# A fused PixArt layer with one load queue, half-width context keys, rotary sums read from PSUM, a new engine split and order, and identity products ahead of the first projection

## The chip, the cores and the metric

One Trainium2 chip, all 8 cores. Each core computes 4 of the 32 batch items on its own; nothing is exchanged between cores. The metric is the device time in microseconds of the slowest core.

## The reference, cut to what matters

```python
# x (32, 256, 256), noise_emb (32, 1, 256), context (32, 77, 256); 16 heads of 16
def _adaln(x, emb, w, b):
    gb = emb[:, 0, :] @ w.T + b
    gamma, beta = jnp.split(gb, 2, axis=-1)
    return (x - mu) * rsqrt(var + EPS) * (1.0 + gamma[:, None, :]) + beta[:, None, :]

xn = _adaln(x, noise_emb, ln1_w, ln1_b)
q, k, v = jnp.split(xn @ qkv_w.T, 3, axis=-1)
x = x + _attn(_rope(q), _rope(k), v) @ sa_out_w.T            # self attention, 256 x 256 scores per head
xn = _adaln(x, noise_emb, ln2_w, ln2_b)
q = _rope(xn @ q_w.T); k = _rope(context @ k_w.T); v = context @ v_w.T
x = x + _attn(q, k, v) @ ca_out_w.T                          # cross attention, 256 x 77 scores per head
xn = _adaln(x, noise_emb, ln3_w, ln3_b)
return x + (gelu(xn @ ffn_w1.T + ffn_b1) @ ffn_w2.T + ffn_b2)  # DFF = 1024
```

## The kernel before, in words

All arithmetic is float32 or its rounded form `f32r`. A projection keeps float32 accuracy by splitting each operand into a rounded high part and a low part and summing three `f32r` products (`split_product`, L1117): high by high, low by high, high by low. So each weight needs a high copy (ScalarE, `weight_high`, L662) and a low part (`weight_low`, L837 on VectorE, L583 on GpSimd), and each activation too (`split_high`, `split_low`).

Every batch item goes through three sublayers, A (self attention), B (cross attention) and C (feed forward). In A: statistics, `power` (GpSimd), `normalise` (xn, L888 on VectorE, L678 on ScalarE), `norm_transpose` (L1162), `modulate` (L691), the split, then `project` for q, k and `project_values`. `rotate` (L905 to L909) applies the rotary angles on VectorE: the projection in PSUM times cosine goes to `rot_c`, times sine to `rot_s`, and two additions of these two SBUF tensors follow. `rotated_high` and `rotated_low` split the result, and 12 DMAs per item (`spread`, L452, all issued by SyncE) lay high and low parts of q and k into `q_st_A` and `k_st_A`, where one head takes 64 partitions. Then `scores_self` (L1218) multiplies them, `maxima_self` (L951) takes the row maximum of each head from PSUM, `max_transpose`, `max_copy` and the DMA `max_rows` (L505) put the negated maximum into the stacked queries, `shifted_self` (L1246) computes the shifted scores transposed, `exps` (L740) are ScalarE's exponentials, `weighted` (L1282) multiplies by the values, and `output_natural`, `divide`, `output_transpose`, `output_product` and `residual` end the sublayer. B is the same against 77 context keys with 6 stacking DMAs and a clearing one per item (`scores_cross` L1233, `shifted_cross` L1259). C is `hidden` (L1117 on `t_hi_C`), `gelu` (L767), its split and `feed_forward_out` (L1332).

The order of work is written out by hand for every engine at the end of each engine's block, one call after another, with the batch items interleaved. An engine runs its list in that order and waits on semaphores. `BANKS` and `PROBS` say which PSUM bank and which probability buffer each tile takes. Loads are issued in two lists, one on SyncE (L380) and one on ScalarE (L380, L670 is its first table load). Stacked tensors are zeroed on VectorE (L832) and GpSimd (L550 to L565) and then filled by DMA. Three products with zeros (L1099) open TensorE's list.

The cross scores before, per item 8 calls of 2 products, each over all 128 partitions with the two heads' keys side by side in a block-diagonal `k_st_b`:

```python
last = mm(o[:, j * 2 * LCP:(j + 1) * 2 * LCP].rearrange("p (q n) -> p q n", q=2),
          q_st["B"][:, 2 * c + j, t * P:(t + 1) * P],
          k_st_b[:, 2 * c + j, :, bt * LCP:(bt + 1) * LCP], start=True, stop=True)
```

## Time and profile before

| | us |
|---|---|
| median of 3 runs (lowest, highest) | 248.49 (247.42, 248.67) |
| the profiled execution | 248.84 |
| its span, from first to last instruction, slowest core | 246.8 |
| spans of its eight cores | 239.0 to 246.8 |
| TensorE, VectorE, ScalarE, GpSimd busy | 201.3, 160.9, 126.7, 88.7 |
| DMA | 19.95 MB, of them 7.57 MB read from HBM |

A matmul's busy time overlaps that of the next, so a pitch (start to start, or a run of them by its count) says more than the duration of one. A row of a timeline merges neighbours of one kind ("x4"). In a window's row the granted clock 1.00 is 2.4 GHz and 0.50 is 1.2 GHz.

### The profile page before, as it was taken

Reading aid. Unit: us, or ns where it says so; the run is one execution under the profiler, and the core shown is the slowest. Engines: PE = TensorE matmul, PEld = TensorE weight load, DVE = VectorE, ACT = ScalarE, POOL = GpSimd, SP = SyncE. Lnnn points to the kernel's source line nnn. Section 1 sums busy time; section 2 is a strip of 40 time slices with the busy share of each in tenths; the row PEclk is TensorE's granted clock in tenths of the full one; section 3 lists DMA queues with packets and bytes.
Section 4 is the critical chain, followed back from the end, with each engine's and each line's share of the span. In section 5 each row is a group of like instructions: output and inputs, shape, how many; then the busy total and the mean of one; then the engine's idle time right before and its main releaser. Section 6 shows DMA issues by size and latency. Waiting matters only on the chain.

```text
span 246.8 us, 4713 instructions; the slowest of 8 cores (239.0 to 246.8 us)
## 1 busy us (share of the span) xinstructions
PE 201.3 (82%) x1693; PEld 160.9 (65%) x1693; DVE 160.9 (65%) x359; ACT 126.7 (51%) x241; POOL 88.7 (36%) x96
## 2 busy tenths in 40 slices
PE   7125946195699868997989979999999999998995
PEld 2013935184456744667656668667978999798895
DVE  3575763999348971798969976347656675047553
ACT  0205546041574367240788635696898446942240
POOL 7563519757500252002412211034253756243400
PEclk9855786659569995697999995799999999999999
DMA  5999894321400045031350040031000140001101
GB/s 135 296 305 232 234 221 142 104 85 42 136 7 8 0 117 147 0 90 52 105 156 3 10 131 0 8 104 31 7 4 5 30 143 5 3 0 45 41 4 43
DMA packets 16402, 19.95 MB, mean 81 GB/s; under 512 B 1916, under 2 KB 14428, under 8 KB 16092
## 3 DMA queue, kind: packets, MB, share of 16 engines
q1 hardware_dynamic: 14684, 14.80, 21.0%
q10 hardware_dynamic: 1696, 4.85, 7.2%
q8 instruction: 14, 0.23, 0.4%
q14 instruction: 8, 0.07, 0.1%
HBM read 7.57 MB, written 1.05 MB: 35 GB/s over the span
## 4 chain that ended last, share of the span: by engine, by line
PE 45%; DMA 18%; SPq 15%; DVE 13%; issue 3%; ACT 3%; POOL 1%; DVEq 0%; ACTq 0%
PE bank L1117 18%; SPq L452 13%; DMA stage<-in_wck 8%; PE bank L1282 6%; DMA k_st_A<-rot_c_k 6%; PE bank L1332 5%; DVE mx_A L951 5%; PE bank L1218 3%; PE bank L1233 3%; DMA q_st_B<-rot_c_c 3%; SPq L380 2%; PE bank L1259 2%; PE bank L1291 2%; DVE rot_c_q L908 2%; PE bank L1162 2%
## 5 line engine op out<-in xcount | busy, mean ns | idle before, releaser
L740 ACT ACTIVATE probs<-bank 128x512 f32<-128x512 f32 (+1 forms) x96 | 50.3, 604 | 21.5 <-PE bank L1246 16.1
L951 DVE TENSOR_REDUCE mx_A<-bank 128x2 f32<-128x512 f32 x64 | 39.8, 680 | 12.5 <-PE bank L1218 12.3
L767 ACT ACTIVATE h_f<-bank,small_t 128x256 f32<-128x256 f32 x32 | 13.4, 470 | 19.0 <-PE bank L1117 12.1
L1282 PE MATMUL bank<-probs,v_a 128*32 128x256 f32 x256 | 21.0, 454 | 1.9 <-ACT probs L740 1.9
L583 POOL TENSOR_TENSOR w_lo<-stage,w_hi 128x512 fp32r<-128x512 f32 (+1 forms) x8 | 17.2, 2161 | 14.2 <-ACT w_hi L662 14.2
L629 POOL TENSOR_TENSOR h_lo<-h_f,h_hi 128x512 fp32r<-128x512 f32 x12 | 15.5, 1288 | 16.9 <-DVE h_hi L1019 16.9
L1246 PE MATMUL bank<-q_st_A,k_st_A 64*128 64x256 f32 x128 | 16.5, 368 | 4.2 <-DMA q_st_A<-m_rows_t 2.8
L1218 PE MATMUL bank<-k_st_A,q_st_A 64*128 64x256 f32 x128 | 15.6, 342 | 4.5 <-DMA k_st_A<-rot_c_k 2.6
L1117 PE MATMUL bank<-t_hi_C,w_hi 128*128 128x256 f32 x64 | 18.9, 295 | 0.4 <-DVE t_lo_C L899 0.4
L1332 PE MATMUL bank<-w_hi,h_hi 128*128 128x256 f32 x64 | 18.6, 290 | 0.0
L1162 PE MATMUL bank<-ident,xn 128*128 128x128 f32 x48 | 9.4, 328 | 11.3 <-DVE xn L888 11.3
L1246 PEld LDWEIGHTS bank<-q_st_A,k_st_A 64*128 64x128 f32 x128 | 11.6, 234 | 10.7 <-issue 5.4
L1332 PE MATMUL bank<-w_hi,h_lo 128*128 128x256 f32 x64 | 18.1, 282 | 0.0
L1332 PE MATMUL bank<-w_lo,h_hi 128*128 128x256 f32 x64 | 18.1, 282 | 0.0
L1117 PE MATMUL bank<-t_lo_C,w_hi 128*128 128x256 f32 x64 | 18.1, 282 | 0.0
L1117 PE MATMUL bank<-t_hi_C,w_lo 128*128 128x256 f32 x64 | 18.1, 282 | 0.0
L1218 PEld LDWEIGHTS bank<-k_st_A,q_st_A 64*128 64x128 f32 x128 | 10.5, 208 | 10.9 <-issue 4.7
L960 DVE TENSOR_REDUCE mx_B<-bank 128x4 f32<-128x308 f32 x32 | 13.4, 470 | 5.5 <-PE bank L1233 5.5
L1019 DVE CAST h_hi<-h_f 128x512 fp32r<-128x512 f32 x16 | 8.2, 510 | 13.3 <-ACT h_f L767 13.3
L1162 PEld LDWEIGHTS bank<-ident,xn 128*128 128x128 f32 x48 | 6.4, 167 | 14.0 <-issue 11.8
L1117 PE MATMUL bank<-t_hi_A,w_hi 128*128 128x256 f32 x32 | 11.8, 370 | 3.6 <-DVE t_lo_A L899 2.6
L608 POOL TENSOR_TENSOR t_lo_A<-t_f_A,t_hi_A 128x512 fp32r<-128x512 f32 x3 | 3.8, 1265 | 28.9 <-DVE t_hi_A L894 28.9
(171 smaller groups left out, 559.3 us busy)
## 6 DMA issues: line engine op xcount, KB each, us to landing
stage<-in_w ACTq DMA_DIRECT2D x2, 1024.0 KB, 21.6
q_st_A<-rot_h_q SPq DMA_DIRECT2D x16, 128.0 KB, 2.3
k_st_A<-rot_h_k SPq DMA_DIRECT2D x16, 128.0 KB, 2.3
q_st_B<-rot_h_c SPq DMA_DIRECT2D x16, 128.0 KB
lnw_s<-in_lnw ACTq DMA_DIRECT2D x3, 512.0 KB, 9.7
q_st_A<-rot_c_q SPq DMA_DIRECT2D x8, 128.0 KB, 2.4
k_st_A<-rot_c_k SPq DMA_DIRECT2D x8, 128.0 KB, 2.9
q_st_B<-rot_c_c SPq DMA_DIRECT2D x8, 128.0 KB
```

What stands on the lines that cost most here:

```text
L452: sp.dma_start(dst[slot:P:BLK, :, :].bitcast(f32), src).then_inc(signal, 16)
L583: g.tensor_tensor(w_lo[:, columns(name)], stage[:, columns(name)], w_hi[:, columns(name)].bitcast(f32), ALU.subtract).then_inc(w_lo_ready[ ...
L629: g.tensor_tensor(h_lo[:, r], h_f[:, r], h_hi[:, r].bitcast(f32), ALU.subtract)\
L740: s_.activation(probs[0:rows, PROBS[f"{s}{k}"][bt], :], bank(f"{s}shift{k}", bt)[0:rows, :], ACT.Exp, scale=SCALE).then_inc(p_done[s].sem, 1)
L767: s_.activation(h_f[:, ring(bt, k), j, :], bank(f"F{k}", bt)[:, j * L:(j + 1) * L], ACT.Gelu, bias=b1_t[:, 2 * k + j:2 * k + j + 1]).then_ ...
L951: v.reduce_max(mx["A"][:, t, par, pair:pair + 2], bank(f"Ascore{k}", bt).rearrange("p (a n) -> p a n", a=2), AX.X).then_inc(mx_done["A"].s ...
L1117: last = mm(out_, l, r, start=(k == 0), stop=(k == n - 1))
L1162: last = tr(o[:, c * L + t * P:c * L + (t + 1) * P], xn[:, t, c * P:(c + 1) * P], ident[:])
L1218: last = mm(o[par][:, j * L:(j + 1) * L], q_st[f"A{bt % 2}"][r, 2 * c + j, t * P:(t + 1) * P], k_st[bt % 2][r, 2 * c + j, :], start=True, ...
L1246: last = mm(o[par][:, t * L:(t + 1) * L], k_st[bt % 2][r, pair, t * P:(t + 1) * P], q_st[f"A{bt % 2}"][r, pair, :], start=True, stop=True)
L1282: last = mm(o[VW * j:VW * (j + 1), :], l, r, start=(t == 0), stop=(s == "B" or t == NT - 1))
L1332: last = mm(o[t][:, 0:D], h_, w__[:, 2 * k + j, :], start=(k == 0 and j == 0 and n == 0), stop=(k == NF // 2 - 1 and j == 1 and n == 2))
```

## The change

It rewrites the lists of all engines, the tables `BANKS` and `PROBS`, and these parts:

1. Loads. SyncE alone issues what the front needs, in order of need: x(0), small, norm weight 0, wq, wk, rope, wv, context, wck, wcv, x(1), norm weight 1, wsa. ScalarE issues the rest (wcq, norm weight 2, x(2), wca, w1, bias, w2, x(3)) only once wsa has landed (`hold_loads`) and after its work for item 0.
2. Zero fills. GpSimd makes none of the large ones. ScalarE writes `q_st_A0`, half of `k_st_b`, `q_st_B`, `q_st_A1` and `k_st_A1` ahead of its first other work; VectorE writes `k_st_A0` and the other half. `k_st_b` has half its former width.
3. Rotary sums. The sine product is written back into its PSUM bank and the two sums read it there; `rot_s` is gone.
4. Cross scores. Each head's product runs in its own 64 partitions: 4 calls of 8 products of 128 x 78, 32 per item. The context keys need 6 stacking DMAs, not 12.
5. Stacking. The 12 DMAs per item of A (6 of B) are dealt out between SyncE and ScalarE.
6. Engine split. w1 and w2 are rounded in four pieces; some `weight_high`, `rotated_high`, `max_copy`, `output_high`, `values_self` go to VectorE, some `split_high` and `gelu_high` to ScalarE; GpSimd takes more low parts of the front and fewer of the feed forward.
7. Identity products. `keep_warm` multiplies the identity by itself into a free bank: 24 times between `norm_product_turn(0)` and `project(0, "q")`, 9 more in four places up to the last scores of item 0.
8. Order. On TensorE `scores_self(1, 0..3)` now stand ahead of `shifted_self(0, 0)`, and `scores_self(2, 0)` behind the last shifted scores of item 1; the exponentials of item 0 stay ahead of `modulate(2, "A")` on ScalarE, which stays ahead of the projections of item 2.

```diff
-            kx_s, kx_c = sbe("kx_s", [P, 2, LCA]), sbe("kx_c", [P, 2, LCA])
+            kx_c = sbe("kx_c", [P, 2, LCA])
...
-        k_st_b = sb("k_st_b", [P, NPAIR, 2, LCA], f32r)
+        k_st_b = sb("k_st_b", [P, NPAIR, LCA], f32r)
...
-            load_input(0); load_small(); load_weight("q"); load_weight("k"); load_weight("v"); load_input(1)
...
+            load_input(0); load_small(); load_norm_weight(0); load_weight("q"); load_weight("k"); load_rope()
+            load_weight("v"); load_context(); load_weight("ck"); load_weight("cv"); load_input(1)
+            load_norm_weight(1); load_weight("sa"); clear_rows(0, "A"); ones_rows(0); clear_rows(0, "B")
+            ones_rows(1); clear_rows(1, "A"); ones_rows(2); stack_queries_high(0, "A", "q", 1)
+            stack_queries_low(0, "A", "q", 0); stack_keys_high(0, 0); stack_keys_low(0, 0)
...
+            def clear(stack, signal):
+                act.wait_ge(warm_zeros, 1)
+                s_.activation(stack.rearrange("p a n -> p (a n)"),
+                              probs[:, 0, 0:1].to_broadcast([P, stack.shape[1] * stack.shape[2]]), ACT.Copy).then_inc(signal, 1)
...
+            zero_queries("A0"); zero_context_keys(1); zero_queries("B"); zero_queries("A1"); zero_keys(1)
+            norm_product_copy(0); modulate(0, "A"); weight_high("k", 0); weight_high("v", 0); context_high()
+            weight_high("ck", 0); weight_high("cv", 0); rotated_high(0, "q"); stack_queries_high(0, "A", "q", 0)
+            rotated_high(0, "k"); stack_keys_high(0, 1); stack_queries_low(0, "A", "q", 1); stack_keys_low(0, 1)
+            values_cross(0); values_cross(1); values_cross(2); normalise(1, "A"); values_cross(3); hold_loads("sa")
+            load_weight("cq"); modulate(1, "A"); split_high(1, "A"); load_norm_weight(2); load_input(2)
...
-                v.tensor_tensor(sin_out, src, sinv.to_broadcast([P, 2, width]), ALU.mult).then_inc(sin_signal, 1)
+                v.tensor_tensor(src, src, sinv, ALU.mult).then_inc(sin_signal, 1)
                 dve.wait_ge(*sin_value)
-                v.tensor_tensor(cos_out[:, 0, :], cos_out[:, 0, :], sin_out[:, 1, :], ALU.subtract).then_inc(rot_signal, 1)
+                v.tensor_tensor(out[:, 0, :], out[:, 0, :], src[:, 1, :], ALU.subtract).then_inc(rot_signal, 1)
...
+            for k in range(10):
+                maxima_self(0, k)
+            rotate(1, "q"); rotate(1, "k")
+            for k in range(10, 16):
                 maxima_self(0, k)
...
+            def keep_warm(k, n):
+                if k == 0:
+                    pe.wait_ge(ident_ready, 1)
+                o = fill(f"Gwarm{k}", 0)
+                for _ in range(n):
+                    last = mm(o[:, 0:P], ident[:], ident[:], start=True, stop=True)
...
-                o = fill(f"Bscore{k}", bt)
...
+                o = [fill(f"Bscore{2 * c + par}", bt) for par in range(2)]
+                for t in range(NT):
+                    for j in range(2):
+                        for par in range(2):
+                            r, at = slice(SROW * par, SROW * (par + 1)), (2 * t + j) * LCP
+                            last = mm(o[par][:, at:at + LCP], q_st["B"][r, 2 * c + j, t * P:(t + 1) * P],
+                                      k_st_b[r, 2 * c + j, bt * LCP:(bt + 1) * LCP], start=True, stop=True)
...
+            norm_product(0); norm_transpose(0, "A"); norm_product_turn(0); keep_warm(0, 24); project(0, "q")
+            project(0, "k"); project_values(0); project_context_keys(0); project_context_keys(1); norm_product(1)
```

## Rows read from the trace of the kernel before

**Rows 1.** Spans of the cores: span, mean granted clock.
```profile
core 2: 246.8 us, clock 0.861
die 0 (median of its cores): 242.2 us, clock 0.883
```

**Rows 2.** Windows: length; busy PE, PEld, DVE, ACT, POOL; granted clock; DMA share, GB/s.
```profile
17.00:28.00 11.00, 7.76 (x45) 6.71 (x46) 5.70 (x17) 4.42 (x9) 4.31 (x5) 0.50 0.99 246
...
98.00:128.00 30.00, 26.21 (x220) 20.33 (x220) 25.49 (x55) 14.26 (x29) 4.23 (x4) 0.86 0.28 82
128.00:160.00 32.00, 29.58 (x268) 22.42 (x272) 23.17 (x54) 19.95 (x40) 5.20 (x7) 0.84 0.11 30
160.00:200.00 40.00, 39.24 (x391) 33.30 (x381) 24.83 (x75) 30.72 (x58) 16.98 (x18) 1.00 0.14 41
```

**Rows 3.** Timeline of core 2, start to 28 us: start, duration, engine, line.
```profile
1.45 5.49 PE L1099 MATMUL bank<-rot_s 128*128 128x512 f32 x6 [1.45 <-DVE rot_s L829]
...
10.02 4.37 POOL L558 MEMSET k_st_b<- 128x1248 f32 x4
10.12 6.91 DVE L888 TENSOR_SCALAR xn<-xr,mv_A,rstd_A 128x256 f32<-128x256 f32 x2 [0.66 <-POOL nmr_A L603]
...
19.33 0.28 ACT L670 ACTIVATE gb_t<-bank 128x128 f32<-128x128 f32 x1 [10.30 <-PE bank L1143]
...
22.78 0.58 PE L1117 MATMUL bank<-t_hi_A,w_hi 128*128 128x256 f32 x1 [2.58 <-DVE t_lo_A L899]
...
25.82 0.69 DVE L905 TENSOR_TENSOR rot_c_q<-bank,rope_t 128x512 f32<-128x512 f32 x1 [1.27 <-PE bank L1117]
...
27.48 0.42 DVE L909 TENSOR_TENSOR rot_c_q<-rot_c_q,rot_s 128x256 f32<-128x256 f32 x1
```

**Rows 4.** Timeline of core 2, stacking and scores of item 0.
```profile
29.33 2.53 SPq L452 DMA_DIRECT2D q_st_A<-rot_h_q  x4
...
39.00 1.90 ACT L662 ACTIVATE w_hi<-stage 128x2048 fp32r<-128x2048 f32 x1
...
42.10 5.74 POOL L583 TENSOR_TENSOR w_lo<-stage,w_hi 128x512 fp32r<-128x512 f32 x2
42.68 0.77 PEld L1218 LDWEIGHTS bank<-k_st_A,q_st_A 64*128 64x128 f32 x12 [1.37 <-DMA k_st_A<-rot_c_k]
...
44.04 4.08 DVE L908 TENSOR_TENSOR rot_c_q<-rot_c_q,rot_s 128x256 f32<-128x256 f32 x1
...
48.38 7.48 DVE L951 TENSOR_REDUCE mx_A<-bank 128x2 f32<-128x512 f32 x12
```

**Rows 5.** The chain that ended last, in order of time: start, duration.
```profile
36.41 6.23 DMA k_st_A<-rot_c_k
...
98.31 1.22 PE bank L1218 x4
...
128.42 0.55 PE bank L1218 x4
...
232.44 6.02 PE bank L1117 x48
```

**Rows 6.** Timeline of core 2: first shifted scores; runs of TensorE products.
```profile
63.29 2.37 PE L1246 MATMUL bank<-q_st_A,k_st_A 64*128 64x256 f32 x16 [2.81 <-DMA q_st_A<-m_rows_t]
...
200.94 2.02 PE L1233 MATMUL bank<-k_st_b,q_st_B 128*128 128x156 f32 x16 [0.40 <-DMA q_st_B<-rot_c_c]
...
209.23 0.69 PE L1259 MATMUL bank<-q_st_B,k_st_b 64*77 64x256 f32 x8
209.85 0.38 PE L1332 MATMUL bank<-w_hi,h_hi 128*128 128x256 f32 x1
```

**Rows 7.** The page's DMA issues: size, median us from issue to landing.
```profile
q_st_A<-rot_h_q SPq DMA_DIRECT2D x16, 128.0 KB, 2.3
```

**Rows 8.** Waits of SyncE's queue: total, times, longest.
```profile
SPq L452 <- ACT rot_h_q L724: 20.3, 4, 10.3
SPq L452 <- ACT rot_h_c L724: 14.2, 3, 10.6
```

More of the change, by code:

```diff
@@ new lines @@
+    "AoT": (0, 3, 3, 0),
+    "Aon0": (3, 5, 4, 4),
+    "Aon1": (0, 0, 0, 6),
+    "Aout": (3, 4, 5, 1),
+    "Apv0": (7, 5, 2, 3),
+    "Apv1": (2, 6, 2, 1),
+    "Ascore0": (5, 5, 5, 3),
+    "Ascore1": (2, 2, 1, 1),
+    "Ascore2": (1, 4, 0, 6),
+    "Ascore3": (3, 6, 4, 0),
+    "Ascore4": (7, 1, 2, 3),
+    "Ascore5": (4, 0, 5, 5),
+    "Ascore6": (5, 7, 0, 4),
+    "Ascore7": (2, 3, 7, 7),
+    "Ascore8": (1, 4, 4, 6),
+    "Ascore9": (6, 6, 3, 1),
+    "Ascore10": (3, 3, 5, 0),
+    "Ascore11": (7, 1, 0, 3),
@@ new lines @@
+    "Ashift13": (5, 2, 5, 3),
+    "Ashift14": (3, 7, 4, 4),
+    "Ashift15": (0, 3, 7, 0),
+    "BlnT": (2, 7, 2, 5),
+    "BmT": (1, 6, 1, 0),
+    "BoT": (1, 6, 3, 6),
+    "Bon0": (6, 1, 1, 5),
+    "Bon1": (2, 7, 6, 1),
+    "Bout": (7, 4, 3, 0),
+    "Bpv0": (5, 3, 3, 6),
+    "Bpv1": (1, 5, 4, 0),
+    "Bscore0": (3, 5, 7, 1),
+    "Bscore1": (7, 7, 2, 6),
+    "Bscore2": (1, 0, 0, 5),
+    "Bscore3": (6, 5, 4, 2),
+    "Bscore4": (0, 4, 6, 0),
+    "Bscore5": (5, 0, 5, 7),
+    "Bscore6": (4, 6, 2, 3),
@@ new lines @@
+    "Bscore7": (3, 7, 0, 4),
+    "Bshift0": (5, 2, 1, 5),
+    "Bshift1": (2, 3, 6, 1),
+    "Bshift2": (6, 0, 5, 6),
+    "Bshift3": (2, 1, 3, 0),
+    "Bshift4": (4, 5, 4, 2),
+    "Bshift5": (1, 7, 1, 7),
+    "Bshift6": (6, 2, 6, 5),
+    "Bshift7": (2, 4, 5, 1),
+    "ClnT": (7, 7, 7, 3),
+    "F0": (6, 5, 4, 4),
+    "F1": (3, 2, 7, 0),
+    "F2": (4, 7, 5, 7),
+    "F3": (3, 4, 1, 5),
+    "Fout0": (2, 2, 6, 1),
+    "Fout1": (0, 3, 2, 3),
+    "Gctk0": (6, 0, 0, 0),
+    "Gctk1": (7, 0, 0, 0),
@@ L527, in _ @@
+            store(3, 1)
             sp.wait_ge(*out_stored.at(B - 1))
@@ new lines, in _ @@
+            normalise(0, "C"); outputs(3, "A", 1); modulate(0, "C")
+            for k in range(7):
+                exps(1, "B", k)
+            stack_queries_high(2, "B", "c", 0); stack_queries_low(2, "B", "c", 1); exps(1, "B", 7)
+            outputs(1, "B", 0); gelu(0, 0); outputs(1, "B", 1); gelu_high(0, 0); gelu(0, 1); gelu_high(0, 1)
+            normalise(3, "B"); gelu(0, 2); gelu_high(0, 2); modulate(3, "B"); gelu(0, 3); gelu_high(0, 3)
+            for k in range(8):
+                exps(2, "B", k)
@@ L823, in _ @@
+            gelu(2, 1); gelu(2, 2); normalise(3, "C"); gelu(2, 3); modulate(3, "C")
             for k in range(4):
@@ new lines, in _ @@
+            normalise(3, "A")
+            for k in range(16):
+                maxima_self(2, k)
+            negate(2, "A"); divide(1, "A", 0); divide(1, "A", 1); rotate(0, "c"); rotated_high(0, "c")
+            rotate(3, "q"); output_low(1, "A"); rotate(3, "k"); rotated_high(3, "k"); residual(1, "A")
+            for k in range(8):
+                maxima_cross(0, k)
+            negate(0, "B"); statistics(1, "B"); maxima_self(3, 0); maxima_self(3, 1); variance(1, "B")
+            for k in range(2, 12):
@@ new lines, in _ @@
+            for k in range(4, 8):
+                maxima_cross(1, k)
+            negate(1, "B"); variance(0, "C"); max_copy(1, "B"); rotate(2, "c"); rotated_high(2, "c")
+            divide(3, "A", 0); divide(3, "A", 1); split_high(0, "C"); split_low(0, "C"); output_high(3, "A")
+            output_low(3, "A"); residual(3, "A"); statistics(3, "B"); maxima_cross(2, 0); variance(3, "B")
+            maxima_cross(2, 1); maxima_cross(2, 2); maxima_cross(2, 3); divide(1, "B", 0)
+            for k in range(4, 8):
+                maxima_cross(2, k)
@@ L1104, in weights @@
                 if bt == 0:
-                    engine = "dve" if name in LOWS["dve"] else "pool"
-                    pe.wait_ge(w_lo_ready[engine], LOWS[engine].index(name) + 1)
+                    for engine, low in LOWS.items():
+                        done = [k + 1 for k, (n, _) in enumerate(low) if n == name]
+                        if done:
+                            pe.wait_ge(w_lo_ready[engine], done[-1])
             def fill(name, bt):
```

812 lines of the change are left out of this document (392 added, 420 removed).

## The prediction

> **What bounds the kernel now.** I read the spans of the cores first, then the windows, then the chain that ended last, then the timeline at the places the chain names. All eight cores do the same work; the slowest takes 246.8 us, the median of its die 242.2 [rows 1]. The profiled execution took 248.84 us, so 2.0 us lie outside the span; it is 0.35 us above the median of 248.49. The sum below is made against 248.84.
>
> The windows divide the span in two. From 160 us on TensorE is full: 39.2 of 40 us busy at granted clock 1.00 [rows 2]. There only TensorE's own work counts. Ahead of 128 us it is not: between 98 and 128 us it is busy 26.2 of 30 us at 0.86, and VectorE is busy 25.5 [rows 2]. So the span is a path up to the scores of item 3 at 128.4 us, and 118.4 us of mostly full TensorE behind them [rows 5]. The path has four marks: the first projection at 22.8 us, scores of item 0 at 42.7, shifted scores of item 0 at 63.3, scores of item 2 at 98.3 [rows 3 to 6]. I ask how far each mark moves, and then what TensorE's work behind the last one gains or loses.
>
> **First projection and scores of item 0.** Before, normalising item 0 took 6.91 us for two instructions that lie exactly beside GpSimd's zero fill of `k_st_b` (4.37 us) and the next one; only then came the transposes, the norm product and its copy at 19.3 us, and 3.45 us after that copy's start the first projection [rows 3]. Afterwards GpSimd has no large fill, so that stall goes, 5 to 6 us. What is late next is ScalarE: five fills stand ahead of the same copy. A 2048-element copy took 1.90 us [rows 4]; four of them and one of 1248 elements (in proportion 1.2) are 8.8 us. They can start at 1.4 us, with TensorE's first products [rows 3], so the copy comes at 10.3 us or somewhat later (ScalarE's first table load has no price in these rows) and the projection could start near 14. The loads cover this: 246 GB/s [rows 2] bring the 1.6 MB up to the rope table within some 9 us.
>
> Ahead of it stand 24 identity products. Six records of 512 columns took 5.49 us, three calls, so one call of 512 columns takes 1.8 us, and one of 128 columns a fourth, 0.43 us, at that clock [rows 3]. 24 calls take 10 us at it, 5 us at twice the rate, so they outlast the gap of 3 us between the turned norm product and the projection by 2 to 7 us. I take somewhat over 3, since TensorE has just worked: projection at 17.4, 5.4 earlier than before (range 15 to 21). The gain is the clock: the 12 products of q ran at 0.50 and took 3.04 us to the rotation's start; 48 in the last stage took 6.02, 1.5 us per dozen [rows 2, 3, 5]. Of the three projections q and k count, 2 x 1.5 = 3.1 us; I take 2.7 (bounds 0, if the clock does not rise, and 3.1).
>
> Rotation costs 2.1 us from first to last [rows 3] and the same after. The 12 stacking DMAs start at 29.33, the last is issued by 36.41 and lands 6.2 us later, 13.3 us in all [rows 4, 5]; 0.59 us per issue. With two queues the six issues of each take 3.5 us, and the landing falls toward the median of 2.3 us [rows 7], since ScalarE's loads start only behind these stacks. I take 8 us instead of 13.3. Sum: 5.4 (start) + 2.7 (clock) + 5.3 (stacks) = 13.4 earlier, scores of item 0 at 29.3 (range 26 to 34).
>
> **To the shifted scores of item 0.** Before: 20.6 us. An addition of two SBUF tensors took 4.08 us where its neighbour of the same size took 0.42, beside GpSimd's 5.74 us of weight parts [rows 3, 4]. With one operand in PSUM and the maxima ahead of it this is gone (3.7 us; if GpSimd holds it all the same, the cost is 0 to 3.7 again). The rotation of k for item 1 now stands in this stretch, 2.1 us. The maxima stay: 12 in 7.48 us [rows 4], 0.62 us each, 10 us for 16. Net -1.5: shifted scores at 48.4, 14.9 us earlier.
>
> **To the scores of item 2, and of item 3.** Before: 35.0 and 30.1 us [rows 5, 6]. The order of the steps is the same (exponentials, output copy, modulate, projections, rotations, stacks), so only the halved stack issue counts, 7.1 us to 3.5, each time exposed, and VectorE's work does not fall: casts and copies come to it as low parts leave. ScalarE pays 6 issues per item, 3.5 us; these I place in its idle time, half of that stretch (14.3 of 30 us busy) [rows 2]; without that cover they cost 3.5 us per item. I take -5.5 for the first stretch, which also gains from the scores of item 1 being partly done, and -1.5 for the second, as VectorE's 25.5 busy us in 30 leave little [rows 2]. Scores of item 3 at 128.4 - 14.9 - 7.0 = 106.5 us (range 100 to 115).
>
> **Behind them.** TensorE is nearly full, so its work is the price. Cross scores take 32 products per item for 16. Sixteen over 128 partitions took 2.02 us, 0.126 each, although 156 columns are less than the 256 of products with pitch 0.125 [rows 5, 6]: the 128-column weight load sets the pace. Products in 64 partitions with 77-column weights came 8 in 0.62 us, 0.078 each [rows 6], and 77/128 of 0.126 is 0.076. So the new ones, 128-column weights, cost 0.12 each and 3.9 us per item, +1.9. Item 0's stand ahead of the mark; three items give +5.6 us (bounds 0 and 5.6). The stretch of half clock, 128 to 160 us at 0.84, cost this core about 5 us that its die's median did not lose [rows 1, 2]; whether the slowest core meets such a stretch again I can't tell, and keep it (bounds -5 and 0). The new owners of splits in the feed forward cost nothing as long as TensorE has other work; that is so until the last item, where the order is as before.
>
> **The sum.** 248.84 - 14.9 - 7.0 + 5.6 = 232.5 us. Rounded up to 233 for waits that a new order brings.
>
> **A rule of the notes against this price.** The Trainium skill (TensorEngine Tiling (Array Packing), "Tiling Modes") says that different tiles can execute weight loads and matmuls in parallel. By it the two heads' loads would overlap and cross scores cost what they did. The 0.078 us pitch speaks against it [rows 6], so it is a rival only.
>
> **Rivals.**
> - The halves' weight loads overlap, and a pair takes one load's time: 16 pairs of 0.126 us are 2.0 us per item, the +5.6 falls away: 227. For it: adjacent products alternate the halves. Against: the shifted cross products alternate them too, at 0.078. Chance 0.12.
> - The front's gain is not passed on. VectorE, 85% busy from 98 to 128 us, sets the middle, and items 2 and 3 wait for its maxima: then of the front's 14.9 some 3 are lost again and nothing is gained in the middle: 248.8 - 12 + 5.6 = 242. For it: the busy share [rows 2]. Against: much of its idle time was the wait for stacks. Chance 0.22.
> - The identity products don't do their work: they run all at half clock, 10.3 us, and the clock is lost again before the scores: +5 in the front and +2.7 for the projections: 240. Chance 0.10.
> - Slower: ScalarE becomes the path. It executes in order, and a stack that waits on it for a rotation holds the exponentials behind it. SyncE waited 20.3 + 14.2 us for such parts [rows 8]. Were all of this and 30 issues of 0.59 us (17.7) paid on ScalarE in place of the 7.0 gained and uncovered, the time would be 232.5 + 7.0 + 34.5 + 17.7 less the 37.0 us that it was idle in the three windows from 98 to 200 us (102 less 65.0 busy) [rows 2], it would be 255. It decides from the point where uncovered waits on ScalarE exceed 16 us (248.5 - 232.5). Against: the stacks stand behind exponentials that give them time. Chance 0.04.
> - The middle gains more, and no core has a half-clock stretch late: 232.5 - 5 - 4 = 223. Chance 0.12.
>
> **How the numbers follow.** The forecast has 0.40. The range goes from 222 to 243, which takes in the rivals at 223, 227, 240 and 242 and leaves 255 and the far ends out. A change within 0.5% (247.2 to 249.7) is about what a measurement of this kernel can't tell from none. Faster has all cases but the slower one and a tail of the second: 0.93; same 0.03; slower 0.04.
>
> **What would show it.** Granted clock near 1.00 from the first projection on; first projection near 17 us, not before the 24 products end; scores of item 0 near 29 us; no VectorE instruction of 4 us beside GpSimd in the first 50 us; 4 to 6 stack issues on ScalarE's queue per item; scores of item 3 near 106 us; cross scores near 3.9 us per item; TensorE full from there on. Wrong it is made by a ScalarE row that waits long for rotated parts, by VectorE idle waiting for scores at 50 to 100 us as before, or by a pair of cross products in 0.126 us.

## The result, and the profile after

| | before | after |
|---|---|---|
| median, us (lowest, highest; 9 runs each) | 248.49 (247.06, 249.66) | 251.03 (249.77, 253.04) |
| span of the slowest core | 246.8 | 248.7 |
| TensorE busy, instructions | 201.3, 1693 | 207.8, 1823 |
| VectorE, ScalarE, GpSimd busy | 160.9, 126.7, 88.7 | 158.2, 130.0, 67.3 |

The ratio is 1.0105, 95% interval 1.0062 to 1.0148. The change makes the kernel slower by 1%, 2.6 us by the ratio; the forecast was 233 us, in a range of 222 to 243. Below, a ratio is always to the kernel before on the same chip, and 1% is 2.5 us.

First the spans of the cores after, which answer to [rows 1]. Two of eight are above 247 us, and the mean granted clock of a core is 0.88 to 0.90:

```profile
core 0: 247.2 us, clock 0.876
...
core 2: 248.7 us, clock 0.876
...
core 5: 242.2 us, clock 0.894
...
die 0 (median of its cores): 246.2 us, clock 0.879
die 1 (median of its cores): 243.6 us, clock 0.888
```

The windows of core 2 answer to [rows 2]; the columns are the same:

```profile
17.00:28.00 11.00, 9.52 (x86) 8.73 (x85) 8.70 (x23) 3.25 (x8) 4.24 (x5) 1.00 0.62 141
98.00:128.00 30.00, 26.14 (x244) 19.96 (x244) 23.07 (x54) 15.62 (x31) 7.32 (x7) 0.83 0.29 83
128.00:160.00 32.00, 29.56 (x294) 22.32 (x291) 22.90 (x61) 21.18 (x41) 6.89 (x8) 0.89 0.11 29
160.00:200.00 40.00, 36.17 (x327) 31.26 (x326) 24.32 (x66) 22.82 (x42) 12.09 (x12) 0.87 0.20 50
```

The front is what was forecast: clock 1.00 from 17 to 28 us, where it had been 0.50. The stretch from 160 to 200 us is not. It was the full one, 39.2 of 40 us busy at 1.00; now TensorE is busy for 36.2 of 40 at 0.87.

The marks of core 2, each the start of the first such product, against those of the prediction:

| mark | before | forecast | after |
|---|---|---|---|
| first projection | 22.8 | 17.4 | 16.3 |
| scores of item 0 | 42.7 | 29.3 | 30.5 |
| shifted scores of item 0 | 63.3 | 48.4 | 60.0 |
| scores of item 2 | 98.3 | 77.9 | 90.8 |
| scores of item 3 | 128.4 | 106.5 | 121.0 |
| end of the span | 246.8 | 230.5 | 248.7 |

So 12 us gained up to the scores of item 0 are 3.3 at its shifted scores, and the 7.4 us gained by item 3's scores are more than given back behind them, where 127.7 us follow instead of 118.4.

Timeline of TensorE around the shifted scores of item 0, kernel after, core 2 (start, duration, engine, line, tiles, count; in brackets the idle time ahead of it and what ended it):

```profile
50.38 0.56 PE L1318 MATMUL bank<-ident_r,nm_A 128*32 128x128 f32 x2
57.72 2.08 PE L1334 MATMUL bank<-k_st_A,q_st_A 64*128 64x256 f32 x16 [6.79 <-DMA k_st_A<-rot_c_k]
59.99 0.80 PE L1365 MATMUL bank<-q_st_A,k_st_A 64*128 64x256 f32 x4 [0.19 <-DVE mx_A L1010]
```

TensorE waits for 6.8 us for the stacks of item 1, and its list has the shifted scores of item 0 (L1365) behind item 1's scores (L1334). ScalarE's timeline says why these stacks are late:

```profile
33.96 1.02 ACT L726 ACTIVATE t_f_A<-bank,gb 128x256 f32<-128x256 f32 x2 [5.78 <-PE bank L1278]
...
35.02 0.34 ACTq L419 DMA_DIRECT2D lnw_s<-in_lnw  x1
...
37.36 0.45 ACTq L419 DMA_DIRECT2D stage<-in_w  x1
...
37.93 0.39 ACTq L419 DMA_DIRECT2D xr<-in_x  x1
...
44.65 1.43 ACTq L454 DMA_DIRECT2D q_st_A<-rot_h_q  x2
...
49.21 0.60 ACTq L454 DMA_DIRECT2D k_st_A<-rot_c_k  x1
```

Seven loads of 3.4 MB together are issued between 35.0 and 37.9 us, behind a modulate that waited for TensorE, and the stacks of item 1 from 44.65 us on. The last of them, issued at 49.21, needs 8.5 us to land; the median landing before was 2.3 us [rows 7].

In the back part the cross scores wait. Two rows of TensorE's timeline:

```profile
169.01 1.78 PE L1352 MATMUL bank<-k_st_b,q_st_B 64*128 64x78 f32 x16 [1.79 <-DMA q_st_B<-rot_c_c]
...
195.49 2.73 PE L1352 MATMUL bank<-k_st_b,q_st_B 64*128 64x78 f32 x32 [2.04 <-DMA q_st_B<-rot_c_c]
```

The gaps are short, but what lies behind them also runs slower: on core 2 the clock is 1.00 for the first microsecond of the second row and 0.53 for the rest of it. One window of core 0 in each kernel, before and then after:

```profile
185.00:205.00 20.00, 19.59 (x169) 19.25 (x169) 13.20 (x35) 10.99 (x23) 12.86 (x12) 1.00 0.18 55
```

```profile
185.00:205.00 20.00, 17.96 (x161) 16.17 (x161) 10.95 (x27) 8.63 (x17) 5.26 (x6) 0.83 0.22 56
```

After, the mean clock of this window is 0.83 on all eight cores, before it was 1.00 on all eight.

### The profile page after: what moved, and what is told of

It is laid out like the page before. It is cut to its first block, busy times and chain, and to the rows that moved or that the text cites. A ratio compares the mean times of both kernels' runs of the same rounds, so it can differ in the third digit from the quotient of the medians.

```text
span 248.7 us, 5043 instructions; the slowest of 8 cores (242.2 to 248.7 us)
## 1 busy us (share of the span) xinstructions
PE 207.8 (84%) x1823; PEld 169.2 (68%) x1823; DVE 158.2 (64%) x383; ACT 130.0 (52%) x239; POOL 67.3 (27%) x84
## 3 DMA queue, kind: packets, MB, share of 16 engines
HBM read 7.57 MB, written 1.05 MB: 35 GB/s over the span
## 4 chain that ended last, share of the span: by engine, by line
PE 55%; DMA 15%; ACT 9%; issue 8%; DVE 6%; ACTq 4%; SPq 2%; POOL 1%; DVEq 0%; POOLq 0%
PE bank L1224 18%; PE bank L1401 8%; PE bank L1451 8%; DMA k_st_A<-rot_c_k 7%; PE bank L1352 5%; DMA q_st_B<-rot_c_c 4%; PE bank L1248 4%; ACTq L454 4%; PE bank L1334 4%; ACT probs L777 2%; PE bank L1365 2%; DVE mx_A L1010 2%; PE bank L1410 2%; PE bank L1278 2%; DMA q_st_B<-rot_h_c 2%
## 5 line engine op out<-in xcount | busy, mean ns | idle before, releaser
L1010 DVE TENSOR_REDUCE mx_A<-bank 128x2 f32<-128x512 f32 x64 | 39.6, 684 | 19.6 <-PE bank L1334 19.3
L1334 PE MATMUL bank<-k_st_A,q_st_A 64*128 64x256 f32 x128 | 16.9, 385 | 16.6 <-DMA k_st_A<-rot_c_k 14.9
L805 ACT ACTIVATE h_f<-bank,small_t 128x256 f32<-128x256 f32 x32 | 13.4, 471 | 30.5 <-PE bank L1224 26.9
L1334 PEld LDWEIGHTS bank<-k_st_A,q_st_A 64*128 64x128 f32 x128 | 12.3, 253 | 22.9 <-DMA k_st_A<-rot_c_k 15.7
L1019 DVE TENSOR_REDUCE mx_B<-bank 128x4 f32<-128x308 f32 x32 | 13.3, 472 | 13.1 <-PE bank L1352 13.1
L1224 PE MATMUL bank<-t_lo_C,w_hi 128*128 128x256 f32 x64 | 19.3, 301 | 0.0
L1224 PE MATMUL bank<-t_hi_C,w_lo 128*128 128x256 f32 x64 | 19.3, 301 | 0.0
L1352 PE MATMUL bank<-k_st_b,q_st_B 64*128 64x78 f32 x128 | 12.0, 343 | 8.1 <-DMA q_st_B<-rot_c_c 5.7
L1352 PEld LDWEIGHTS bank<-k_st_b,q_st_B 64*128 64x128 f32 x128 | 11.1, 255 | 11.1 <-DMA q_st_B<-rot_c_c 6.9
L601 POOL TENSOR_TENSOR w_lo<-stage,w_hi 128x512 fp32r<-128x512 f32 x11 | 14.1, 1293 | 15.4 <-DVE w_hi L902 12.6
L1451 PE MATMUL bank<-w_lo,h_hi 128*128 128x256 f32 x64 | 18.1, 283 | 0.0
L1451 PE MATMUL bank<-w_hi,h_lo 128*128 128x256 f32 x64 | 18.1, 282 | 0.0
L644 POOL TENSOR_TENSOR h_lo<-h_f,h_hi 128x512 fp32r<-128x512 f32 x8 | 10.3, 1297 | 20.0 <-DVE h_hi L1077 11.8
L1365 PE MATMUL bank<-q_st_A,k_st_A 64*128 64x256 f32 x128 | 14.9, 355 | 0.9 <-DVE mx_A L1010 0.6
L1365 PEld LDWEIGHTS bank<-q_st_A,k_st_A 64*128 64x128 f32 x128 | 11.0, 225 | 4.8 <-issue 2.5
L1224 PEld LDWEIGHTS bank<-t_hi_C,w_hi 128*128 128x128 f32 x64 | 13.6, 212 | 0.5 <-issue 0.4
L786 ACT ACTIVATE o_st<-bank 128x512 f32<-128x512 f32 x16 | 9.4, 597 | 8.5 <-PE bank L1401 8.5
L1224 PEld LDWEIGHTS bank<-t_lo_C,w_hi 128*128 128x128 f32 x64 | 13.6, 213 | 0.0
```

Of the source, the lines that this page charges most:

```text
L601: g.tensor_tensor(w_lo[:, cols], stage[:, cols], w_hi[:, cols].bitcast(f32), ALU.subtract).then_inc(w_lo_ready["pool"], 1)
L644: g.tensor_tensor(h_lo[:, r], h_f[:, r], h_hi[:, r].bitcast(f32), ALU.subtract)\
L805: s_.activation(h_f[:, ring(bt, k), j, :], bank(f"F{k}", bt)[:, j * L:(j + 1) * L], ACT.Gelu, bias=b1_t[:, 2 * k + j:2 * k + j + 1]).then_ ...
L1010: v.reduce_max(mx["A"][:, t, par, pair:pair + 2], bank(f"Ascore{k}", bt).rearrange("p (a n) -> p a n", a=2), AX.X).then_inc(mx_done["A"].s ...
L1019: v.reduce_max(mx["B"][:, :, par, 2 * c:2 * c + 2], bank(f"Bscore{k}", bt)[:, 0:4 * LCP].rearrange("p (t a n) -> p t a n", t=NT, a=2)[:, : ...
L1224: last = mm(out_, l, r, start=(k == 0), stop=(k == n - 1))
```

## Experiments

**Loads of ScalarE earlier.**

```diff
-            load_weight("cq"); modulate(1, "A"); split_high(1, "A"); load_norm_weight(2); load_input(2)
-            weight_high("cq", 0); load_weight("ca"); load_weight("w1"); load_bias(); load_weight("w2")
-            norm_product_copy(1); load_input(3); weight_high("sa", 0); rotated_high(1, "q")
+            load_weight("cq"); act.wait_ge(*stacked["A"].at(0)); load_norm_weight(2); load_input(2)
+            load_weight("ca"); load_weight("w1"); load_bias(); load_weight("w2"); load_input(3)
+            modulate(1, "A"); split_high(1, "A"); weight_high("cq", 0)
+            norm_product_copy(1); weight_high("sa", 0); rotated_high(1, "q")
```

> The changed kernel with ScalarE's second group of loads (norm weight 2, x of item 2, wca, w1, bias, w2, x of item 3; issued at 35.0 to 38.4 us so far, behind the modulate of item 1) issued as soon as the stacks of item 0 have landed, near 30.5 us. Theory A (these loads stand in the way of item 1's stacks, whose last one took 8.5 us to land): some 3.4 MB at 250 GB/s are 13.6 us, so they end near 44.5, just before the stacks of item 1 are issued (44.65 to 49.2); scores of item 1 come near 52 instead of 57.7, shifted scores of item 0 near 54.5 instead of 60.0, and the time is 4 to 6 us less than the changed kernel's 251.0, 245 to 247. Theory B (the stacks are slow for their own form, small rows into many partitions): scores of item 1 stay at 56 to 58 and the time within 1 us of 251. A cost that both share: 7 issues of 0.6 us ahead of modulate delay it by up to 1 us, as it waits until 33.96 anyway.

Measured: 247.33 us, ratio 0.9988 (0.9946 to 1.0029), 1.2% less than the change. The landing of the last stack fell from 8.5 to 4.4 us, and on core 2 the scores of item 1 came 9.2 us after ScalarE's first stack issue (45.91) instead of 13.1. As the front itself had started 1.3 us later in this execution, they came at 55.1, and the shifted scores of item 0 behind them:

```profile
55.12 2.08 PE L1335 MATMUL bank<-k_st_A,q_st_A 64*128 64x256 f32 x16 [2.69 <-DMA k_st_A<-rot_c_k]
57.39 0.79 PE L1366 MATMUL bank<-q_st_A,k_st_A 64*128 64x256 f32 x4 [0.19 <-DVE mx_A L1011]
```

Theory A holds for the landing, and a good half of its gain arrives: 2.9 us of the 4 to 6 that were expected.

**One identity product.** `for _ in range(n)` in `keep_warm` becomes `range(1)`. This leaves one in place of the 24, and also one in each of the four later places, where 9 stood.

> The changed kernel with one identity product in place of 24, 1, 1, 2 and 5. It computes the same. The 48 records of the 24 took 5.5 us, from 10.9 to 16.5, at granted clock 1.00, and the split of item 0 would have been ready at 13.6, so without them the projection starts up to 2.9 us earlier. Theory of the prediction (they hold the clock; worth 2.7 us over the projections of item 0): the clock from 14 to 24 us falls to 0.50 and scores of item 0 come within 1 us of 30.5, so the time is 250 to 252. Rival (the clock would have stayed up without them, as the norm product has just run): scores of item 0 at 27.6 and, if the front counts, 248.

Measured: 246.63 us, ratio 0.9920 (0.9872 to 0.9968), 1.85% less than the change. The rival was right that they cost time, though not in its reason. Here are the products in the changed kernel, on core 2 and then on core 1, and behind them the projection without them (core 2):

```profile
10.92 5.58 PE L1248 MATMUL bank<-ident 128*128 128x128 f32 x48
16.26 0.36 PE L1224 MATMUL bank<-t_hi_A,w_hi 128*128 128x256 f32 x1
```

```profile
11.02 8.21 PE L1248 MATMUL bank<-ident 128*128 128x128 f32 x48
18.99 0.37 PE L1224 MATMUL bank<-t_hi_A,w_hi 128*128 128x256 f32 x1
```

```profile
11.02 0.65 PE L1248 MATMUL bank<-ident 128*128 128x128 f32 x2
13.81 0.58 PE L1224 MATMUL bank<-t_hi_A,w_hi 128*128 128x256 f32 x1 [2.13 <-DVE t_lo_A L961]
14.19 0.41 PE L1224 MATMUL bank<-t_lo_A,w_hi 128*128 128x256 f32 x1
```

Without the products the split is there at 13.8 us, and q and k run at a pitch of 0.21 us, 24 of them till 19.1. With them, q and k run at 0.12 us but begin at 16.3 in the best case and end at 19.1 as well. So at best the products give back just what they take; that q and k gain nothing more is seen on core 2, the best case. Where the clock is low for part of them, they take up to 8.2 us: over the cores the projection started between 16.3 and 19.0 in the changed kernel, and at 13.7 or 13.8 on all eight without them. The metric is the slowest core. This explains a part of the gain: the shifted scores of item 0 come on average over the cores at 58.7 us in place of 60.8, 2.1 us earlier, and the run is 4.6 us faster. What the nine later products share in this, and where the other 2.5 us arise, is not shown.

**Item 0 ahead of item 1 in TensorE's list.**

```diff
-            for k in range(4):
-                scores_self(1, k)
             for k in range(4):
                 shifted_self(0, k)
-            weighted(0, "A", 0); scores_self(1, 4); scores_self(1, 5); shifted_self(0, 4); weighted(0, "A", 1)
...
+            weighted(0, "A", 0); shifted_self(0, 4); weighted(0, "A", 1); scores_self(1, 0); shifted_self(0, 5)
+            scores_self(1, 1); shifted_self(0, 6); scores_self(1, 2); weighted(0, "A", 2); shifted_self(0, 7)
+            scores_self(1, 3); scores_self(1, 4); scores_self(1, 5); scores_self(1, 6); weighted(0, "A", 3)
```

> The changed kernel with TensorE's list altered alone: the eight scores of item 1 no longer stand ahead of the shifted scores of item 0 but between and behind them, as in the kernel before (the first one behind the fifth shifted pair and the second weighted product). Theory A (the order turns the late stacks of item 1 into a wait of item 0): the maxima rows of item 0 are issued at 51.5 and land near 54, so its shifted scores start at 54.5 instead of 60.0 and ScalarE's exponentials with them; 3 to 5.5 us of that reach the end, so the ratio to the kernel before falls from 1.0105 to 0.99 to 1.00. Theory B (VectorE sets the middle: the maxima of item 1 start when its stacks are there, at 57.7, whatever TensorE does before): shifted scores of item 0 come early, but scores of item 2 stay near 90.8 and the ratio stays at 1.005 to 1.012.

Two further runs, which moved only the first four shifted scores and left the rest of the list as it was, gave no time: in that order the engines wait for each other in a circle, with and without the early loads.

Measured: 267.84 us, ratio 1.0712 (1.064 to 1.0784). This was my own reading of the trace, and it fell. TensorE's row on core 0 shows that the order was not what held the shifted scores:

```profile
59.03 1.22 PE L1365 MATMUL bank<-q_st_A,k_st_A 64*128 64x256 f32 x8 [5.90 <-DMA q_st_A<-m_rows_t]
```

The maxima rows, issued at 53.70, took 5.3 us to land. That they stood behind the same stacks and loads is my reading; no run here separates it. And between the shifted scores of item 0, the scores of item 1 now find their banks held: product after product waits 0.8 to 1.4 us in turn for exponentials and for maxima. The bank table was made for the other order and was not changed, so the loss of 6% is that of this mixture, not of the order alone.

**Both, and all three.** 

> The early loads and the single identity products together. Each alone took the ratio to the kernel before from 1.0105 to 0.9988 and to 0.9920. If the two are independent (the one shortens the landing of item 1's stacks, the other the start of item 0), their gains of 1.2% and 1.85% add: 0.980, 243 us. If the early start of item 0 already moves the loads and stacks apart by itself, 0.988 to 0.992.

Measured: 240.52 us, ratio 0.9657 (0.9608 to 0.9707). This beats the kernel before by 3.4%, and it is more than the 3% that the two gave one by one. In the run with early loads alone, the projection had started at 17.5 to 18.9 us on every core, so that part of its gain was hidden. Neither case of the expectation (0.980, or 0.988 to 0.992) came.

> All three: early loads, single identity products, and item 0's shifted scores ahead of item 1's scores. With early loads the stacks of item 1 landed at 55 and the shifted scores of item 0 came at 57.4, 2.4 us later; the maxima rows of item 0 would let them come at about 54. So theory A gives 1 to 3 us beyond the two edits: 0.97 to 0.98. Theory B (VectorE) gives nothing beyond them, 0.98, or a loss, as the maxima of item 1 come later: up to 0.99.

Measured: 255.91 us, ratio 1.0271 (1.0221 to 1.0322). On core 2 the shifted scores of item 0 came at 53.3 instead of 57.7, and the end still 13 us later. Earlier shifted scores of item 0 were worth nothing with item 1's scores put between them.

**All stacks on SyncE.** ScalarE's 21 calls of `stack_...` are dropped, and SyncE's list issues both halves.

> The changed kernel with all stacks issued by SyncE again, 12 per item of A and 6 of B, none by ScalarE. The prediction said that splitting halves a stretch of 0.59 us per issue: then scores of item 0, now at 30.5, come 3.5 us or more later (34), those of item 2 and 3 too, and the ratio rises from 1.0105 to 1.03. Rival (the stacks are bound by what the queues carry and by landing, which rose from 2.3 to 3.1 to 4.2 us when two queues issued): scores of item 0 come under 1.5 us later, and ScalarE is spared 22 issues; the ratio stays within 0.5% of 1.0105 or falls.

Measured: 256.15 us, ratio 1.0271 (1.0202 to 1.0339), 1.7% or 4.1 us above the change. The split gains over the kernel, but less at item 0's scores than I gave it. On core 2, projections began at 16.3 us in both and SyncE's issues at 20.8; with one queue the last was out at 29.0, with two at 26.0, and the scores of item 0 came at 32.1 instead of 30.5. The run also changes the order within the stacks, and puts item 0's maxima rows behind all twelve stacks of item 1, so the 4.1 us are not those of the queue count alone. At item 0, 3.0 us of issuing are 1.6 us at the scores. The rest is landing: the last stacks took 3.7 us with one queue and 5.1 with two. The last issues with two queues and with one:

```profile
25.39 0.58 ACTq L454 DMA_DIRECT2D k_st_A<-rot_c_k  x1
```

```profile
27.70 1.26 SPq L454 DMA_DIRECT2D k_st_A<-rot_c_k  x2
```

**The kernel before with the fills moved.** GpSimd's four `zero_context_keys` go to ScalarE's list ahead of `norm_product_copy(0)`.

> The kernel before with one part of the change alone: the four zero fills of the context keys' stack go from GpSimd to ScalarE (1248 elements each, about 1.2 us by the 1.90 us for 2048), ahead of its first copy. Nothing else is changed, the list of every engine is the old one. The normalising of item 0 then loses its 6.9 us beside GpSimd's fill. Theory of the prediction (a gain in the front is passed on): projection and scores of item 0 come 4 to 6 us earlier (37 to 39 instead of 42.7) and the ratio is 0.976 to 0.984. Rival (the middle, set by VectorE, swallows it): ratio 0.993 to 1.00.

Measured: 248.70 us, ratio 1.0005 (0.9949 to 1.006). Normalising took 2.6 us instead of 6.9 and the projection started at 19.3 on core 2, but scores of item 0 came at 42.9 as ever. ScalarE's rows say what is next late (lines of that kernel):

```profile
23.80 0.72 ACT L700 ACTIVATE c_hi<-ctx_f 128x624 fp32r<-128x624 f32 x1 [4.67 <-DMA ctx_f<-in_ctx]
27.40 0.63 ACT L665 ACTIVATE w_hi<-stage 128x512 fp32r<-128x512 f32 x1 [2.87 <-DMA stage<-in_wck]
27.93 1.08 ACT L681 ACTIVATE xn<-xr,nmr_A,rstd_A 128x256 f32<-128x256 f32 x2
28.92 0.62 ACT L727 ACTIVATE rot_h_q<-rot_c_q 128x512 fp32r<-128x512 f32 x1
```

It waits 7.5 us for the context and for wck, and the rounded q of item 0 is queued behind them. VectorE's stall, which looked like the cause, lay beside this wait. The spread of the cores of the kernel before says the same: on core 3 the projection came at 17.9 us, 4.9 earlier than on core 2, and the scores of item 0 at 40.2, 2.5 earlier.

**The same with ScalarE's bulk loads behind its rounding of wck.**

> The kernel before with the zero fills of the context keys' stack on ScalarE, as in the run that gave 1.0005, and now also with ScalarE's bulk loads (norm weight 2, x of item 2, wca, w1, bias, w2, x of item 3, 3.4 MB) issued only behind its rounding of wck. In that run the projection of item 0 came at 19.3, but ScalarE stood at 27.4 in front of wck, which had not landed, with the rounded q of item 0 queued behind it, so the stacks began at 29.6 as ever. Theory (the front is held by the loads, not by VectorE's stall): wck lands by 20, the stacks begin at 22 to 24, scores of item 0 come at 36 to 38 instead of 42.7, and the ratio falls to 0.975 to 0.985. Rival (what the front gains is lost in the middle): scores of item 0 early and the ratio at 0.99 to 1.00.

Measured: 242.81 us, ratio 0.9772 (0.9706 to 0.9839). The stacks began at 25.1 instead of 29.3, and the ratio is the one expected; the place is not. The loads, now issued from 18.1 to 21.6, fall upon the stacks, and scores of item 0 come at 47.0 on core 2, here, and at 41.2 on core 4:

```profile
47.03 1.22 PE L1224 MATMUL bank<-k_st_A,q_st_A 64*128 64x256 f32 x8 [14.38 <-DMA k_st_A<-rot_c_k]
```

Only behind them is it earlier, the shifted scores of item 0 at 58.0 to 64.0 and scores of item 3 at 121.4 to 127.7. Moving the loads was worth 2.3% here, where moving the fills alone was worth nothing.

**Identity products in a real gap.** On top of the version with 0.9657: `keep_warm(1, 14)` behind the context values, directly ahead of `scores_self(0, 0)`.

> The version with early loads and single identity products (0.9657 of the kernel before), with 14 identity products in the wait for item 0's stacks (TensorE idle from 26.3 to 29.7 there), where the granted clock fell to 0.50 until 39.5. At 0.229 us a call these take 3.2 us and leave no gap. Theory (products keep the clock where a gap stands, and did nothing ahead of the projection as there the clock was 1.00 anyway): the scores of item 0 and the projections of item 1 run at 1.00, shifted scores of item 0 come 2 to 4 us earlier and the ratio is 0.950 to 0.960. Rival (what is behind waits for VectorE's maxima, 0.62 us each, and for stacks): the clock is up but the ratio within 0.4% of 0.966. Second rival: the products do not hold the clock at all.

Measured: 242.42 us, ratio 0.9802 (0.9726 to 0.9879). Core 4 from 30 to 40 us, with the products and then without (the version 0.9657):

```profile
30.00:40.00 10.00, 9.21 (x59) 7.00 (x58) 6.95 (x12) 2.85 (x6) 2.51 (x2) 0.83 0.91 227
```

```profile
30.00:40.00 10.00, 9.40 (x43) 7.10 (x44) 6.35 (x10) 2.85 (x6) 2.50 (x2) 0.50 0.79 215
```

The clock is up, and TensorE does 59 instructions in place of 43; the shifted scores of item 0 still came at 55.1 on both. The mechanism of the first rival holds: ahead of 55 us landing and VectorE set the pace, and the higher clock gained nothing. Its ratio, within 0.4% of 0.966, does not: the products cost. The intervals of the two versions lie apart (0.9608 to 0.9707, and 0.9726 to 0.9879). The two were not timed side by side; by the medians, 242.42 beside 240.52 and later 240.82, it is 1.6 to 1.9 us, by the ratios 3.6, so the size is open.

> The same with 12 more identity products ahead of the scores of item 1, where TensorE is idle from 49.5 to 55.4 and works at 0.50 until 63.5. At half clock a call takes 0.46 us, so 12 take 5.5 us. Theory: the clock rises 4 to 6 us earlier than at 63.5 and 1 to 3 us more are gained than by the 14 alone. Rival: exponentials on ScalarE and maxima on VectorE set the stretch from 57 to 84 us, so nothing more is gained, or up to 1 us lost where the products outlast the gap.

Measured: 245.82 us, ratio 0.9917 (0.9869 to 0.9965). Beside the run above, on the same chip, 12 more products cost 1%, more than the 1 us that the rival allowed; the two intervals just touch (0.9726 to 0.9879 above).

**Cross scores twice.** On the version with 0.9657, in `scores_cross`: `for par in range(2)` becomes `for n, par in enumerate((0, 1, 0, 1))`.

> The version with early loads and single identity products, with each of the 128 products of the cross scores issued twice (the second writes the same values), so 128 products more; it computes the same. The change itself had added 64. By the prediction's price (0.12 us each) and with TensorE full behind item 3's scores, three items' 96 extra products cost 11.5 us and the ratio rises from 0.966 to 1.01. By the pitch that the changed kernel showed at full clock (0.085) they cost 8 us: 0.998. Rival (cross scores stand where TensorE waits for VectorE and ScalarE anyway): under 4 us, 0.98.

Measured: 252.96 us, ratio 1.0172 (1.0093 to 1.025). That is 5.15 points above 0.9657, or 12.8 us for 128 products, 0.100 us each. The intervals of the two versions allow 0.08 to 0.12. Where the clock is 1.00 the products themselves take less, as here on core 0:

```profile
167.67 1.98 PE L1353 MATMUL bank<-k_st_b,q_st_B 64*128 64x78 f32 x32 [1.50 <-DMA q_st_B<-rot_c_c]
```

That is 0.062 us each, 7.9 us for 128. At clock 0.50, on core 4, the same 32 took 3.64 us. So the products are on the path, and some 5 us more follow (2.6 to 7.2 by the intervals) that this run does not place. It adds whole pairs to pairs, so it does not price the split of one product into two.

**Waits of the back part filled.** On both the version with 0.9657 and the change itself:

```diff
-            weighted(1, "B", 2); weighted(1, "B", 3); scores_cross(2, 0); scores_cross(2, 1); hidden(0, 1)
+            weighted(1, "B", 2); weighted(1, "B", 3); hidden(0, 1); scores_cross(2, 0); scores_cross(2, 1)
...
-            weighted(2, "B", 0); feed_forward_out(0, 2); feed_forward_out(0, 3); norm_transpose(1, "C")
-            weighted(2, "B", 1); weighted(2, "B", 2); weighted(2, "B", 3)
+            weighted(2, "B", 0); feed_forward_out(0, 2); norm_transpose(1, "C")
+            weighted(2, "B", 1); weighted(2, "B", 2); weighted(2, "B", 3); feed_forward_out(0, 3)
```

and `split_high(1, "C")` ahead of `residual_out(0, 0)` on VectorE.

> The version with early loads and single identity products once more, as the measure beside which the others of this group stand (0.9657 before). With 14 identity products in the wait for item 0's stacks it had come to 0.9802 on another chip; if those cost nothing, this one comes to 0.975 to 0.980 now; if they cost 3 us, to 0.966 again.

> The version with early loads and single identity products, with two waits of TensorE in the back part filled with work that is ready: hidden(0, 1) ahead of the cross scores of item 2 (TensorE waited 1.69 us for their stacks at 161.9), and the last feed-forward product of item 0 behind the weighted products of item 2, ahead of the cross scores of item 3 (VectorE splits item 1 for C before it adds item 0's result). In the kernel before the granted clock is 1.00 from 165 us on, on all cores; in the changed one it is 0.83 from 185 to 205 on all eight and 0.83 to 0.89 from 145 to 165 on six. Theory (gaps in TensorE's work cost their length and the clock behind them): 2 x 1.7 us of gap and up to 3.4 us of clock come back, 2 to 5 us, ratio 0.95 to 0.96. Rival (the clock falls late for another reason, or the gap only moves to the next wait): within 0.4% of the version without it, measured beside it.

> The changed kernel itself with the two fills of the back part alone. Theory: it gains the same 2 to 5 us and comes to a ratio of 0.99 to 1.00, so the gaps of the back part alone would explain that the change is slower. Rival: 1.005 to 1.015.

Measured, on one chip: without the fills 240.82 us, 0.9657 (0.959 to 0.9725); with them 237.76 us, 0.9549 (0.9491 to 0.9608); the change with them 248.75 us, 1.0002 (0.9951 to 1.0053). TensorE's row ahead of the cross scores of item 2, without (core 0) and with (core 2):

```profile
158.21 1.52 PE L1353 MATMUL bank<-k_st_b,q_st_B 64*128 64x78 f32 x16 [1.81 <-DMA q_st_B<-rot_c_c]
```

```profile
161.42 1.09 PE L1353 MATMUL bank<-k_st_b,q_st_B 64*128 64x78 f32 x16 [0.19 <-DMA q_st_B<-rot_c_c]
```

And the window around it on core 0, without and with:

```profile
145.00:165.00 20.00, 18.07 (x161) 14.35 (x159) 10.73 (x28) 13.62 (x26) 6.27 (x8) 0.84 0.19 45
```

```profile
145.00:165.00 20.00, 19.93 (x205) 16.18 (x202) 13.77 (x39) 15.28 (x30) 7.17 (x9) 1.00 0.19 45
```

A gap of 1.8 us is filled, 1.9 us more are busy, and 205 products, partly others, run instead of 161. The clock of this window is 1.00 on all eight cores with the fill; without it it was under 0.95 on six of eight. The second wait is only moved: with the fill 1.9 us stood ahead of item 3's cross scores still, and the window from 185 to 205 has 0.86 to 1.00. In total 1.1% came back, and 1.0% in the change, which is then level with the kernel before. The forecast of 2 to 5 us holds, at 3.1 and 2.6. 237.76 us is the best version, 4.5% below the kernel before.

## Why the prediction was wrong

**Front.** Projection at 16.3 on core 2 (forecast 17.4), scores of item 0 at 30.5 (29.3), the clock at 1.00: the size was right and its parts were not. The stall of VectorE was taken for the path because it was long and stood ahead of the projection; taken away alone it gained nothing (1.0005), as ScalarE's wait for wck ended later. The step "the gain is the clock" of 2.7 us left out that the products ahead of q outlast the gap by as much as q and k gain: 19.1 us with and without them on the best core. The overrun of "2 to 7 us" was in the text, and a value near its lower end went into the sum. The stacks took 9.6 us from first issue to the scores, where 8 was taken.

**To the shifted scores of item 0: the step that failed.** Forecast were 19.1 us behind the scores of item 0; it took 29.5. Of the excess of 10.4 us, 3.6 lie ahead of the negated maxima. The scores ran at clock 0.50, with identity products among them, and VectorE waited 1.5 us for them between its first ten maxima, which ended at 39.2. Then it waited 2.6 us for the projection of q of item 1, which had been done ahead of these scores before and now stood among them. The two rotations that followed were in the sum; the last maximum ended at 49.5. The other 6.8 us are landing. The negated maxima were ready at 50.0 us, and 10.0 us went by to the shifted scores, where it had been 3.2. The prediction says "the loads cover this" and "ScalarE's loads start only behind these stacks": it followed them past item 0's stacks and not to item 1's, on which they fell. It could have been estimated: 7.57 MB read from HBM at the 246 GB/s of [rows 2] are 31 us, and 24 stacks of 128 KB for items 0 and 1 are 13 us more, so by this estimate 44 of the first 55 us are spoken for and each pause of the transfers counts. Between 30 and 35 us they moved 2 GB/s. TensorE's list has item 1's scores ahead of these shifted scores, so the wait shows there; the other order, with the banks as they are, costs more.

**The middle.** From the shifted scores of item 0 to the scores of item 2 took 30.8 us, forecast 29.5; from there to item 3's 30.2, forecast 28.6. The step of the halved stack issue, 7.1 us to 3.5, "each time exposed", was mis-sized: half of it is taken by longer landing (1.6 us of 3.0 remained at item 0, where one queue and two can be compared). All the same the version with one queue is 4.1 us slower over the kernel.

**Behind item 3's scores.** It took 127.7 us, forecast 124.0, before 118.4. The price of the cross scores, +5.6 us, is a second step that failed: 3.9 us per item were forecast and 2.0 are measured at clock 1.00, which is what the item cost before (2.02 us for 16 products, [rows 6]). The row with 32 in 2.73 us above is no such price, as the clock fell within it. These two are, with filled waits on core 0 at clock 1.00, and in the changed kernel on core 3 at 0.50:

```profile
180.25 1.98 PE L1353 MATMUL bank<-k_st_b,q_st_B 64*128 64x78 f32 x32 [1.90 <-DMA q_st_B<-rot_c_c]
```

```profile
191.94 3.63 PE L1352 MATMUL bank<-k_st_b,q_st_B 64*128 64x78 f32 x32 [1.83 <-DMA q_st_B<-rot_c_c]
```

A pair takes the time that one product over all partitions took. That is the rival with the chance of 0.12, and the prediction's own sign of being wrong, a pair in 0.126 us. The pitch of 0.078 that spoke against it was that of other products, with 256 columns. The Trainium skill (TensorEngine Tiling (Array Packing), "Tiling Modes") says that different tiles can execute weight loads and matmuls in parallel. The trace agrees with it, at 1.98 us for the 32.

What the back part lost is clock and waits. Here is TensorE on core 1 from item 3's scores on, in the kernel before and then after:

```profile
128.40:241.00 112.60, 106.14 (x1004) 91.20 (x996) 69.51 (x178) 70.20 (x137) 37.57 (x37) 1.00 0.11 34
```

```profile
121.00:245.00 124.00, 113.72 (x1060) 96.70 (x1058) 75.42 (x194) 69.74 (x135) 31.20 (x33) 0.94 0.11 31
```

An estimate from these rows: a clock of 0.94 over 124.0 us withholds 7.4 us of full clock, and 113.7 less 7.4 is 106.3 us of work, against 106.1 before. The work is the same; it runs slower and with more idle time.

What was kept by mistake is "TensorE full from there on". The kernel before has [rows 2] because its work is in an order that keeps it full; the new order leaves waits of about 2 us for the cross stacks, and the clock falls behind them on more cores than before. The fills brought 2.6 us of it back, and some they did not reach: with them the back part of the best version still has a wait of 1.9 us.

**The rivals.** That the front's gain is not passed on had 0.22 and 242 us. It was the nearest to what happened, for a cause that it did not name: VectorE was not the bound, its maxima waited for scores of A, 19.3 us in all. That the halves' loads overlap had 0.12 and 227 us. Its mechanism came true, and its time did not, as the waits outweighed it. The slower rival, ScalarE as the path, did not happen as priced; ScalarE's list did matter, through the loads that it held back. The sum of what was found: 11.1 us for loads and identity products together (1.0105 to 0.9657), 2.6 to 3.1 for the filled waits. With the three mended the change is at 237.8 us, 5 us above the forecast, and that nearness is in part luck: the forecast held 5.6 us for cross scores that cost nothing more.

Not settled: where half of the gain without identity products arises, what the 5 us beyond the products' own time are in the run with doubled cross scores, why the loads and the products together cost more than each alone beyond what the start of the front explains, and how much of the 6% of the other order is due to banks.

## What to carry to other kernels

When a load is postponed, follow it to the next transfer that it meets, not only past the one that it makes way for; sum the bytes that must land in a stretch against the rate of that stretch. A long stall is on the path only if nothing else ends later at the same consumer, so look at every other input of that consumer before the stall is priced. A full engine is the product of an order: with a new order, price its short gaps again, and their clock, and fill a gap with work that is ready rather than with products that do nothing.
